# Weaving the adds of one sort's chunks into the ranks of the next, with a lead of five groups for GpSimd

## What was changed

In layer one `lag_of` gives five groups everywhere, where it gave 13 up to group 79 of 105, then fell to four; in layer two its values stay. `BESIDE` of sorts three and four begins at the groups that `WOVEN` has put ahead of it: 5 of sort two's groups go into the rank of sort three, 14 of sort three's into the rank of sort four, each at five places of the rank, with the one-hots on VectorE and the adds on TensorE. Beside the batches of sort three now run groups 5 to 31 (before 0 to 30, of 33), beside those of sort four groups 14 to 50 (before 0 to 46, of 52).

```diff
--- before.py
+++ after.py
@@ -52,12 +52,13 @@
 RING_L = (13, 15)
 SLOTS_L = (GROUP[0], GROUP[LAST])
 assert GROUP[:LAST] == [GROUP[0]] * LAST
-GROUPS_L = (sum(GROUPS[:LAST]), GROUPS[LAST])
-LEAST_LAG = 4
+LEAD = 5
+LEAST_LAG = 5
 BATCH = 8
 BATCH_BUFS = 2
 BATCHES_BEFORE = [c // BATCH for c in COLS_BEFORE]
-BESIDE = [(0, 0), (0, 19), (0, 31), (0, 47)]
+WOVEN = [(0, 0, 0, 0, 0), (0, 0, 0, 0, 0), (1, 1, 1, 1, 1), (2, 3, 2, 4, 3)]
+BESIDE = [(0, 0), (0, 19), (sum(WOVEN[2]), 32), (sum(WOVEN[3]), 51)]
 assert all(c % BATCH == 0 for c in COLS)
 
 HALF_CODE = 2048.0
@@ -309,9 +310,9 @@
 
         def lag_of(s, g):
 
-            l, gg = int(s == LAST), (GROUPS_BEFORE[s] if s < LAST else 0) + g
-            left = GROUPS_L[0] - gg if l == 0 else 2 * RING_L[1] - (gg - RING_L[1])
-            return min(RING_L[l], max(LEAST_LAG + l, left // 2))
+            if s < LAST:
+                return LEAD
+            return min(RING_L[1], max(LEAST_LAG, (3 * RING_L[1] - g) // 2))
 
         def batches_after(s, g):
 
@@ -321,10 +322,15 @@
 
         def groups_beside(s, group_work, sort_batch):
 
-            for g in range(BESIDE[s + 1][1]):
+            for g in range(*BESIDE[s + 1]):
                 group_work(s, g)
 
                 batches_alone(s + 1, sort_batch, *batches_after(s + 1, g))
+
+        def groups_woven(s, stage, group_work):
+
+            for g in range(sum(WOVEN[s + 1][:stage]), sum(WOVEN[s + 1][:stage + 1])):
+                group_work(s, g)
 
         def groups_rest(s, group_work):
 
@@ -626,11 +632,15 @@
                 for b in range(nb):
                     last = V.tensor_scalar(member[:, b, :], bucket_h[:, cs], float(b), None, ALU.is_equal)
                 own(last)
+                if s > 1:
+                    dve.wait_ge(nhot_used, CHUNKS_BEFORE[s - 1])
+                groups_woven(s - 1, 0, node_hots)
                 unused = member_f if s == 0 else ps[0:EP, 7, 0:1].to_broadcast([EP, BUCKETS[s] * cols])
                 own(V.tensor_tensor_scan(running_f, member_f, unused, 0.0, ALU.add, ALU.bypass))
                 V.tensor_copy(count[:, 0:1], running[:, 0, cols - 1:cols])
                 V.tensor_tensor(count[:, 1:nb], running[:, 1:nb, cols - 1], running[:, 0:nb - 1, cols - 1],
                                 ALU.subtract).then_inc(count_ready, 1)
+                groups_woven(s - 1, 1, node_hots)
                 dve.wait_ge(prefix_done, s + 1)
                 dve.wait_ge(count_ready, s + 1)
 
@@ -669,6 +679,7 @@
                     V.tensor_scalar(offs, offs, 0xFF00, None, ALU.bitwise_and).then_inc(bucket_off_ready, 1)
                 else:
                     V.tensor_copy(offs, row_ps).then_inc(bucket_off_ready, 1)
+                groups_woven(s - 1, 2, node_hots)
 
             def rank_place(s):
 
@@ -682,7 +693,11 @@
                     if s:
                         last.then_inc(moved, 1)
                         dve.wait_ge(moved, MOVED_BEFORE[s] + b + 1)
+                    for g in range(WOVEN[s][3]):
+                        if b == (g + 1) * BUCKETS[s] // (WOVEN[s][3] + 1):
+                            node_hots(s - 1, sum(WOVEN[s][:3]) + g)
                 if s:
+                    groups_woven(s - 1, 4, node_hots)
                     dve.wait_ge(moved_sum, s)
                     V.tensor_copy(spot, ps[0:EP, 7, 0:COLS[s]]).then_inc(spot_ready, 1)
                     dve.wait_ge(spot_ready, s)
@@ -857,9 +872,6 @@
             for s in range(1, NSORT):
 
                 rank_place(s)
-                if s > 1:
-
-                    dve.wait_ge(nhot_used, CHUNKS_BEFORE[s - 1])
                 groups_beside(s - 1, node_hots, sort_batch if s == LAST else sort_pair)
                 if s == LAST:
                     read_sorted(s)
@@ -933,15 +945,18 @@
             def rank_sums(l):
 
                 nb = BUCKETS[l]
+                groups_woven(l - 1, 0, add_up)
                 pe.wait_ge(count_ready, l + 1)
                 T.matmul(pre_ps[:, 0:nb], before[0:EP, 0:EP], count_all[:, 0:nb], start=True, stop=True)
                 T.matmul(tot_ps[:, 0:nb], ones[0:EP, :], count_all[:, 0:nb], start=True, stop=True).then_inc(prefix_done, 1)
+                groups_woven(l - 1, 1, add_up)
                 pe.wait_ge(bucket_of_ready, l + 1)
                 padded = GROUPS[l] * GROUP[l]
                 for q in range(-(-padded // P)):
                     w = min(P, padded - q * P)
                     last = T.matmul(ps[0:1, 7, q * P:q * P + w], bucket_of[:, q:q + 1], ident[:, 0:w], start=True, stop=True)
                 last.then_inc(bucket_row_done, 1)
+                groups_woven(l - 1, 2, add_up)
                 pe.wait_ge(bucket_off_ready, l + 1)
                 if l:
                     moved_f = spare[0:EP, 0:nb * COLS[l]].rearrange("p (b c) -> p b c", c=COLS[l])
@@ -949,7 +964,11 @@
                         pe.wait_ge(moved, MOVED_BEFORE[l] + b + 1)
                         last = T.matmul(ps[0:EP, 7, 0:COLS[l]], ident[0:EP, 0:EP], moved_f[:, b, :], start=b == 0,
                                         stop=b == nb - 1)
+                        for g in range(WOVEN[l][3]):
+                            if b == (g + 1) * nb // (WOVEN[l][3] + 1):
+                                add_up(l - 1, sum(WOVEN[l][:3]) + g)
                     last.then_inc(moved_sum, 1)
+                    groups_woven(l - 1, 4, add_up)
                     pe.wait_ge(spot_ready, l)
 
             def sort_first(batch):
```

## The program it belongs to

```python
# layer one: sum of h over the edges into a node, then a small MLP
neigh = segment_sum(h[src], dst, num_segments=3125)
rst = (1.0 + eps[0]) * h + neigh
x = x + relu(relu(rst @ W1 + b1) @ W2 + b2)
# layer two: one of 16 weights by edge type, summed by source node
h = maximum(layernorm(x), 0)
weights = einsum('rb,bio->rio', coefficients, bases)
msg[e] = h[dst[e]] @ weights[edge_type[e]]
x = x + h @ w_self.T + scatter_add(msg, at src)
```

## Baseline

| | |
|---|---|
| median of three runs | 1235.33 us (1231.86 to 1245.67) |
| the profiled execution's own time | 1237.12 us |
| its span | 1235.3 us |
| mean granted TensorE clock | 0.826 |
| busy: TensorE / VectorE / ScalarE / GpSimd | 902.7 / 715.7 / 372.5 / 840.0 us |
| GpSimd, gathers of layer one (416) | 448.7 us busy, 187.0 us idle before them |
| GpSimd, gathers of layer two (410) | 388.8 us busy, 188.0 us idle before them |
| chain that ended last | POOL 26%, DVE 20%, PE 10%, issue 9% of the span |

### One profiled run, no edit

One profiled execution on the slowest core, in us unless ns is written; L12 is line 12 of the kernel. 1 busy time (PEld: TensorE's weight loads), 2 busy tenths in 40 slices (PEclk: granted clock), 3 DMA queues, 4 the chain that ended last, 5 costly groups with the idle time before them and its releaser, 6 DMA issues.

```text
span 1235.3 us, 13150 instructions
## 1 busy us (share of the span) xinstructions
PE 902.7 (73%) x3799; PEld 573.2 (46%) x3799; DVE 715.7 (58%) x2165; ACT 372.5 (30%) x945; POOL 840.0 (68%) x833
## 2 busy tenths in 40 slices
PE   4777748877753899999949998966665565555564
PEld 2443324444322577767734433844444444444443
DVE  7895579656578899999935432832322332322331
ACT  7443314534310588888804432000000000000001
POOL 0177758777777777777750475777777777777772
PEclk9688878989886899999979998976667766777767
DMA  4444323433342334334333898111121111111124
GB/s 99 125 130 112 106 59 100 135 101 101 106 107 79 106 106 130 111 103 140 104 57 109 267 307 265 53 54 53 51 55 52 53 54 51 54 53 53 52 54 73
DMA packets 50307, 122.86 MB, mean 99 GB/s; under 512 B 16156, under 2 KB 27021, under 8 KB 47487
## 3 DMA queue, kind: packets, MB, share of 16 engines
q0 software_dynamic: 33088, 67.82, 20.9%
q1 hardware_dynamic: 16844, 52.62, 13.6%
q10 hardware_dynamic: 308, 1.60, 0.4%
HBM read 71.86 MB, written 50.10 MB: 99 GB/s over the span
## 4 chain that ended last, share of the span: by engine, by line
POOL 26%; DVE 20%; PE 10%; issue 9%; SPq 3%; DMA 2%; ACT 0%; POOLq 0%; DVEq 0%; ACTq 0%
POOL gathered L421 26%; DVE scratch L741 7%; PE ps L997 3%; SPq L381 3%; DVE node_hot L804 3%; DVE place_val_a L736 3%; PE ps L1079 2%; DVE place_hot L731 2%; DVE spare L630 1%; PE ps L950 1%; DMA gathered<-z_table,row_of 1%; DVE spare L888 1%; PE ps L1046 1%; PE ps L1056 1%; PE ps L1093 1%
## 5 line engine op out<-in xcount | busy, mean ns | idle before, releaser
L421 POOL DMA_INDIRECT gathered<-h_table,row_of x416 | 448.7, 1079 | 187.0 <-issue 121.0
L421 POOL DMA_INDIRECT gathered<-z_table,row_of x410 | 388.8, 948 | 188.0 <-issue 119.8
L997 PE MATMUL ps<-node_hot,gathered 128*128 128x250 f32 x820 | 283.4, 516 | 167.0 <-DMA gathered<-z_table,row_of 167.0
L804 DVE TENSOR_SCALAR node_hot<-iota_f,key_of 128x250 f32<-128x250 f32 x410 | 152.0, 375 | 297.3 <-PE ps L997 288.9
L997 PEld LDWEIGHTS ps<-node_hot,gathered 128*128 128x128 f32 x820 | 210.0, 264 | 239.9 <-issue 204.3
L1001 PE MATMUL ps<-node_hot,gathered 128*128 128x506 bf16 (+1 forms) x1248 | 246.4, 352 | 81.5 <-DMA gathered<-h_table,row_of 63.4
L1001 PEld LDWEIGHTS ps<-node_hot,gathered 128*128 128x128 bf16 x1248 | 126.8, 104 | 186.5 <-issue 121.5
L496 ACT ACTIVATE place_val_b<-place_hot,code_b 125x128 f16<-125x128 f16 x400 | 173.8, 518 | 98.7 <-DVE place_hot L731 98.6
L488 ACT ACTIVATE scratch<-scratch,code_b 125x208 f16<-125x208 f16 (+1 forms) x328 | 114.4, 430 | 183.0 <-DVE scratch L756 183.0
L543 ACT COPY spare<-ps 128x500 f32<-128x500 f32 (+1 forms) x7 | 3.1, 563 | 460.9 <-PE ps L997 460.9
L970 PE MATMUL ps<-scratch,place_val_a 125*128 125x410 f16 x400 | 137.8, 344 | 2.2 <-DVE scratch L741 2.2
(11 more groups left out here) (170 smaller groups left out, 539.1 us busy)
## 6 DMA issues: line engine op xcount, KB each, us to landing
z_table<-spare SPq DMA_DIRECT2D x50, 448.0 KB
z_table<-zeros_z SPq DMA_DIRECT2D x19, 896.0 KB
gathered<-h_table,row_of POOLq DMA_INDIRECT x416
gathered<-z_table,row_of POOLq DMA_INDIRECT x410, 2.5
z_table<-spare SPq DMA_DIRECT2D x50, 52.0 KB
z_table<-zeros_z SPq DMA_DIRECT2D x19, 104.0 KB
out<-x_sb SPq DMA_DIRECT2D x6, 224.0 KB
h_table<-gathered SPq DMA_DIRECT2D x1, 1092.0 KB
```

The lines of the kernel that those rows point to most:

```text
L421: pool.indirect_dma_start(place if s == LAST else place.rearrange("p j d -> p (j d)"), None, z_table if s == LAST else h_table, bass.Indir ...
L804: V.tensor_scalar(node_hot_of[s][:, k % HOTS[s], :], (iota_f if s == LAST else iota_h)[:, 0:WIDE[s]], key_of[s][:, k:k + 1], None, ALU.is_ ...
L997: last = T.matmul(psf[:, bass.ds(offs[i], WIDE[s])], rows, node_hot_of[s][:, k % HOTS[s], :], start=False, stop=False, skip_group_check=True)
```

## Expected

The prediction took GpSimd's gathers to bound layer one. It summed 5.6 us (sort three's end) + 3 (sort four's end) - 5.2 (waits won back) = +3.4, rounded down to +3, giving 1238 us, range 1228 to 1251.

## On the chip

Slower: a run takes 0.82% more time than it did.

The changed kernel takes 1247.47 us (median of 42 runs, 1238.94 to 1254.04), the kernel before 1238.35 us beside it: ratio 1.0082, 95% interval 1.0067 to 1.0096. It is 9 us slower by the medians, 10 by the ratio.

The account below looks back on a forecast made before the run.

Parts of the forecast that it names:

- GpSimd's gathers bound layer one, and weaving removes none of them: Layer one: 416 gathers issued from 56.9 to 638.0 us, 1.40 us each, set its length; weaving removes no gather.
- The shorter lead hardly bites: Sort four's rank, around 380 us, some 50 us long: TensorE waits for gathers there, GpSimd does not wait for TensorE.
- Sort three's late end stalls GpSimd by 5.6 us: End of sort three's batches, after group 31 of 33: 3 chunks stand behind instead of 7, stalling GpSimd about 5.6 us.
- 5.2 us of waits for TensorE may be won back: Layer one's gathers: weaving moves adds into the ranks and can save at most GpSimd's 5.2 us of waiting for TensorE.
- Sort four's late end costs 3 us: End of layer one: two batches follow group 50, the last group is added by 648 or 649, about 3 us later.
- What follows only shifts: Layer two, after layer one's end: untouched by the change, it only shifts in time, with no term of its own.
- The strongest other side that the prediction named: Ends of the sorts: no later, as weaving removes VectorE's and TensorE's backlog; 5.2 us gained, about 1229 us; no separate chance.

## Looking back

### Why the kernel got slower, and where the prediction held

The prediction was 1238 us, 3 us above the before it knew, with a range of 1228 to 1251. Measured were 1247.5 us, inside the range, and 9 us above the before timed with it (1238.35), or 10 by the ratio of 1.0082. The direction was right, and so was the main mechanism, a stall of GpSimd at the late end of sort three. The size was three times what was forecast, and the measured time lies in the range because the range was wide.

The main cause is one number: the sorting batches of sort three now end after group 31 of the 33 groups of sort two, not after group 30. GpSimd then has one group of three gathers left to issue while the new row numbers are made, in place of seven gathers, and stands still for 10.0 us in the trace, where before it did not wait at this point. With that number put back alone the changed kernel took 1.0020 of the time before (interval 0.9995 to 1.0045) in place of 1.0082, and with that number alone changed the kernel before took 1.0051 (1.0027 to 1.0075). That is 0.62% and 0.51%, 8 and 6 us of the 10; the intervals of both reach past 9 us, so they do not contradict the wait of 10.0. What the other 2 to 4 us are, and whether they are more than noise, is open. With this and the end of sort four's batches put back, so that only lead and weaving differ from before, the ratio is 1.0015 (0.9989 to 1.0041).

Point by point:

- *GpSimd's gathers bound layer one, and weaving removes none of them.* Right: 416 gathers at about 1.08 us and a gap of 0.30 us each, and the last one started 11.6 us later, just the 11.5 us by which its waits for row numbers grew.
- *The shorter lead hardly bites.* Right for the change, and only because the weaving is in it. The change with the old lead of 13 groups took 1.0083 (1.0053 to 1.0113), as with the new one. The short lead alone, without weaving, took 1.0340 of the time before: GpSimd waited 49.7 us for TensorE, 34.8 of them in the rank of sort four. The woven adds give back what the short lead takes, and no more that the times show.
- *Sort three's late end stalls GpSimd by 5.6 us.* This is the term that was mis-sized: it measured 10.0 us. The prediction took the step from the issue of the last needed gather to the new rows from the kernel before, as 9.5 us by an average pace; in that trace it is 9.0 us (344.78 to 353.76). In the new order the same step took 14.4 us (349.61 to 364.01). A clear of `z_table`, issued at 349.00 us as soon as 200 chunks were added, ran ahead of the gather of 349.61, which was then used 6.5 us after its start and not 2.7; and TensorE, after 5.1 us of waiting, did the adds in 4.42 us where 2.73 is usual, at a granted clock of 0.66 in 356 to 361 us (1.00 in 350 to 355). Had the step kept its 9.0 us, the wait would have been about 4.6 us, an estimate from the same trace (GpSimd was free at 354.29 us, and its next gather starts 0.26 us after the rows are ready). Before, the same clear came at 349.63, behind the landing that the last batch needed, and the slower gathers behind it held up nothing that GpSimd waited for. With the clears issued eight chunks later the step took 9.3 us and the wait was 4.8 us. It was not a gain: a clear then fell on the end of sort two, whose wait grew to 12.3 us, and that kernel took 1.0135 (1.0092 to 1.0178), partly for reasons that stayed open. The Trainium skill (DMA: Bandwidth & Descriptors, "Issuing engines are not separate DMA queues") says that DMAs from SyncE and GpSimd run on the same 16 DMA engines and interleave; the landing that grew from 2.7 to 6.5 us beside the clear agrees.
- *5.2 us of waits for TensorE may be won back.* This step failed. Those were 17 waits of 0.3 us, which is the gap ahead of every gather ("issue" 238.9 us over 784 gathers is 0.30 too); the changed kernel has 22 of them. There was nothing to win, so the sum should have been 5.6 + 3 and not 5.6 + 3 - 5.2. That 8.6 would have come near the measured 9 to 10 by luck: in the traces its two terms were 10.0 and 1.5.
- *Sort four's late end costs 3 us.* In the profiles the stretch from the last gather's start to the end of the adds grew from 8.4 to 9.9 us. It was 9.6 to 11.1 us in the four kernels with the late end and 7.2 to 8.7 in the four with the old one. In the times it could not be told from nothing: with sort three's end put back the changed kernel took 1.0020 with sort four's late end and 1.0015 without it. Each ratio is known to about 3 us, so a cost of 3 us is not excluded either.
- *What follows only shifts.* Not quite, in the traces. From the end of the adds to the first matmul of the per-relation weights the profiled execution took 20.9 us, before 17.1. The granted clock in that stretch (busy us and instructions of PE, PEld, DVE, ACT and POOL by stretch, then PE clock, DMA share, GB/s), the kernel before first and then the kernel after:

```profile
640.00:650.00 10.00, 4.42 (x14) 2.13 (x14) 3.64 (x7) 0.00 (x0) 0.00 (x0) 0.50 0.20 16
650.00:660.00 10.00, 7.69 (x32) 4.79 (x32) 5.86 (x25) 4.05 (x9) 0.00 (x0) 0.79 0.00 0
```

```profile
660.00:670.00 10.00, 6.98 (x17) 3.91 (x18) 6.35 (x19) 1.65 (x3) 0.00 (x0) 0.50 0.00 0
670.00:680.00 10.00, 8.99 (x33) 5.31 (x32) 5.61 (x22) 5.33 (x14) 0.00 (x0) 0.64 0.00 0
```

Before, TensorE had been busy only 9.9 of the 20 us from 620 to 640, its clock was at 1.2 GHz (0.52 from 630 to 640) already when the small network began, and it rose within the network. After, it was granted 1.00 up to 660 us, and fell just as the network began. The four kernels with the late end of sort four have 19.1 to 20.9 us there, the three others with its old end 17.4, 17.4 and 19.0. So this belongs to sort four's late end if to anything, though the two groups nearly touch, and the times did not show it.

The strongest other side that the prediction named, that the weaving lets the sorts end no later, did not happen: VectorE and TensorE had no backlog at the end of sort three. TensorE waited 5.1 us for the gather that the last batch depended on, and the rows came 10.2 us later than before (363.6 for 353.4).

### What to carry to other kernels

Where a producer is saturated, look at how many pieces it still holds at the moment when its next list is made: the last needed gather and seven behind it (9.8 us) just covered the 9.0 us of landing, adds, batch and decode, and with three behind it (4.7 us) they did not. Work that seems free near such a point, here a clear, can delay the landings that it depends on, so the cover wants a margin over what one trace shows, and moving that work may only move the collision. A row of waits whose mean equals the gap ahead of every instruction offers nothing to win back. Two changes made together may each cost and cover much more than their sum shows: run each alone before saying that one of them is free.

### What the runs showed of the hardware

- One indirect gather of 128 rows took GpSimd 0.95 us and 0.30 us ahead of the next, undisturbed; the longest took 2.9 us, and 3.3 in one kernel. Its rows were used 2.7 us after its start in a quiet stretch and 5.3 to 6.5 us after it beside a clear of two transfers (896 and 104 KB), in five such places of five kernels. A late landing alone does not prove a clear: the last gather of layer one took 5.55 us to land in the kernel before, 38 us after the last clear was issued.
- Between profiles of kernels with the same 416 gathers their busy time was 440.6 to 450.7 us, enough to move the end of layer one by 9 us without any change in the order of work.
